# Maxima over pairs of PSUM banks, one such reduction per step, and another order on the queues of GpSimd and SyncE, in a transformer block on eight cores

## The chip, the cores and the metric

The kernel runs on the 8 cores of one Trainium2 chip. Each core computes half of one batch's tokens of a transformer block: there are 4 batches of 512 tokens, and a core owns 256 query tokens (NQ) while it computes keys and values for all 512 (N). The cores exchange nothing. The metric is the device time in microseconds of the slowest core; the launch costs a little more than the span that the profile shows.

## What is computed

```python
def _ln(x, w, b):
    m = jnp.mean(x, axis=-1, keepdims=True)
    v = jnp.mean(jnp.square(x - m), axis=-1, keepdims=True)
    return (x - m) * jax.lax.rsqrt(v + EPS) * w + b

def _attention(x, gamma_qkv, gamma_attn_out, w_qkv, b_qkv, w_proj, b_proj):
    b, n, c = x.shape
    qkv = (x @ w_qkv + b_qkv) * gamma_qkv
    qkv = qkv.reshape(b, n, 3, H, D)
    q, k, v = (qkv[:, :, 0], qkv[:, :, 1], qkv[:, :, 2])
    scale = D ** (-0.5)
    attn = jnp.einsum('bqhd,bkhd->bhqk', q, k) * scale
    attn = jax.nn.softmax(attn, axis=-1)
    out = jnp.einsum('bhqk,bkhd->bqhd', attn, v).reshape(b, n, c)
    return gamma_attn_out * (out @ w_proj + b_proj)
ada = jax.nn.silu(c) @ w_ada + b_ada
sh_msa, sc_msa, g_msa, sh_mlp, sc_mlp, g_mlp = [a[:, None, :] for a in jnp.split(ada, 6, axis=-1)]
h = _ln(x, ln1_w, ln1_b) * (1 + sc_msa) + sh_msa
x = x + gamma1 * g_msa * _attention(h, gamma_qkv, gamma_attn_out, w_qkv, b_qkv, w_proj, b_proj)
h = _ln(x, ln2_w, ln2_b) * (1 + sc_mlp) + sh_mlp
mlp = jax.nn.gelu(h @ w_fc1 + b_fc1, approximate=True) @ w_fc2 + b_fc2
x = x + gamma2 * g_mlp * mlp
```

There are 16 heads (H) of 16 channels (D); C is 256.

## The kernel before

The program writes one instruction stream per engine by hand, with semaphores between them. An engine works its stream strictly in order: a stage that waits holds up all that stands behind it on its engine, and SyncE (SP) issues its DMAs in the same way. The order of the middle part comes from one list, ORDER, which `attention_order()` builds; each engine walks the list and takes out of it the stages that concern it.

**Start.** The inputs arrive by DMA. VectorE and ScalarE normalise and scale the tokens, TensorE turns them (TURN1_BANKS). Matrix products run in the fp32r type, with each fp32 operand split into a high and a low part and three products summed; so weights and tokens need a `w_high` (a rounded copy) and a `w_low` (the rest). In the kernel before ScalarE makes all three high copies of the q, k and v weights (`weights(...)`, L696) and GpSimd (POOL) the low parts (L1030), after it has filled the blank rows of KP and QP and built `select` (L1016 to L1020).

**Projections.** The list PRELUDE runs seven units of q and k (stage project, L442 and L452), each unit followed on ScalarE by HIGH and FULL, its high and its whole value (L711). Units 0 to 3 give the rows of head group 0, which VectorE assembles (rows, L865). Units 4 and 5 (K_MID, Q_MID) hold groups 1 and 2; their low parts are made by POOL (L1038), and TensorE lays them out with selection matrices (place and place_q, L418), copied out by ScalarE and VectorE into KP and QP (L733, L738, L878). Unit 6 (KQ_LAST) holds group 3; SP moves its rows with 12 SBUF to SBUF DMAs (`move`, L335). The values are made in four parts (v, L410).

**Maxima.** The softmax subtracts each row's true maximum. For each group TensorE computes the scores once in the low-precision type (stage max, L469, one 128x512 bank of MX at a time, two banks in turn), VectorE takes each maximum with tensor_reduce (L887) and splits it into high and low halves (max_split), TensorE turns them (max_turn, L534), and ScalarE copies them out of PSUM into MR (L751). From MR, SP brings them by two small DMAs into spare rows of QP (L344; semaphore max_in[g]), where the score product subtracts them without a matmul of its own. A step that is "direct" does not need those rows: it adds the maxima from MR with a second matmul per score tile (L564), so it waits only for MR (max_copied).

**Attention loop.** 16 steps: 4 groups (g) of 4 key tiles (kt). Step s issues scores (two score banks of two heads each, L560; `exped` guards the reuse of the banks), then ScalarE's exp of both (L759), and one step later the product with the values into O (values, L579). Between them stand the rest of the maxima, at most two to four per step, by the table MAXIMA_BY, then two gate products (gate, L373, in W0 and W1), the second layer norm's shift and scale (ada, L363), and per group the copy, turn and normalisation of the output (o_copy, o_turn, o_norm). Three steps are direct: 0, 4 and 12. The scores have three banks (ST0 to ST2), the turns and the layout two (W0, W1), O one, MX two.

**Tail.** base and proj, the second norm, then the MLP (L630 and L641), and the output DMAs.

Of the kernel before, what the change touches and what calls it, by code (L numbers as in the profile page):

```python
# [26 lines left out]
G = 4  # L27
# [32 lines left out]
def attention_order():  # L60
# [6 lines left out]
    per_group = QT * GH  # L67

    def maxima(upto):
        while issued[0] < min(upto, G * per_group):  # L70
            n = issued[0]
            order.append(("max", n))
            g, i = divmod(n, per_group)
            if i == per_group - 1:
                order.append(("max_split", g))
            if i == TURN_BEHIND - 1 and g >= 2:
                order.append(("max_turn", g - 1))
            issued[0] += 1
# [6 lines left out]
    for s in range(STEPS):  # L85
        g, kt = divmod(s, TT)
        order.append(("scores", s))
        if s == LAST_TURN:
            order.append(("max_turn", G - 1))
        maxima(min(issued[0] + 2, MAXIMA_BY[min(s, len(MAXIMA_BY) - 1)]))  # L90
# [10 lines left out]
        maxima(MAXIMA_BY[min(s, len(MAXIMA_BY) - 1)])  # L101
# [7 lines left out]
def project(*units):  # L109
# [8 lines left out]
MAXIMA_BY = (12, 14, 16, 20, 22, 24, 26, 30, 32)  # L118
LAST_TURN = 10

DIRECT = {(0, 0), (1, 0), (G - 1, 0)}
TURN_BEHIND = 2
ORDER = attention_order()
# [18 lines left out]
def max_of(n):  # L142

    g, i = divmod(n, QT * GH)
    return g, i // 2 % 2, i % 2, i // 4


def block_program(nc, x, cols, rows, w_qk, w_v, w_proj, w_fc1, w_fc2, w_ada, out):
    with ExitStack() as ctx:
# [63 lines left out]
        MX = [ps("MX0"), ps("MX1")]  # L213
        ST = [ps("ST0"), ps("ST1"), ps("ST2")]
        W = [ps("W0"), ps("W1")]
        O = ps("O")
        UNIT_BANKS = [W[0], W[1], ST[2], O, ST[0], ST[1], ST[2]]
        TURN1_BANKS = [MX, ST]

        PLACE_BANKS = {1: (ST[0], W[1], ST[1]), 2: (W[0], W[1], W[0])}  # L220
        ADA_BANKS, ADA2_BANK = (O, W[0]), W[1]
        V_BANKS = [O, W[0], O, W[1]]
        ATT_BANKS = [(W[1], W[1]), (ST[0], ST[2])]
        TURN2_BANKS = [(ST[0], ST[1]), (ST[2], O)]
        FC1_BANKS = [W[0], W[1], *ST, O]
# [62 lines left out]
        def max_half(g, t, half):  # L288
            columns = ms[:, g % 2, t, :].rearrange("p (e r) -> p e r", e=2)
            return columns[:, :, half * PAIRS:(half + 1) * PAIRS]  # L290
# [10 lines left out]
        def max_of_heads(g, t):  # L301
            return nm[:, g % 2, t, :].rearrange("p (e i) -> p e i", e=2)
# [4 lines left out]
        def _(sp):  # L307
# [30 lines left out]
            for stage, *a in ORDER:  # L338
# [19 lines left out]
        def _(pe):  # L358
# [17 lines left out]
            def keep_warm(n, bank=W[1]):  # L376
# [49 lines left out]
            for stage, *a in ORDER:  # L426
                if stage == "project":
# [28 lines left out]
                if stage == "max":  # L456

                    n = a[0]
                    g, t, e, pair = max_of(n)
                    if g == 0:  # L460
                        pe.wait_ge(pair_ready, 2 * (n // 4 + 1))
# [5 lines left out]
                    if n >= 2:  # L467
                        pe.wait_ge(maxed, n - 1)
                    pe.matmul(MX[n % 2][:, :], q_rows(g, e, pair, HALF_ROWS)[:, t * P:(t + 1) * P],  # L469
                              k_rows(g, e, pair, HALF_ROWS), start=True, stop=True).then_inc(max_done, 1)  # L470
                if stage == "place":
# [3 lines left out]
                    if g == 1:  # L475
                        pe.wait_ge(low_ready[0], 1)
                        pe.wait_ge(full_ready[K_MID], 1)
                        pe.wait_ge(full_ready[1], 1)
                        pe.wait_ge(high_ready[1], 1)
                    else:  # L480
                        pe.wait_ge(max_copied, 1)
                        pe.wait_ge(v_copied, TT)
                    for slot in range(PAIRS):
                        place_halves(PLACE_BANKS[g][slot][:, :], g, K_MID, slot, N).then_inc(placed, 1)
                    if g == 1:
                        pe.wait_ge(low_ready[1], 1)
                        pe.wait_ge(full_ready[Q_MID], 1)
                        place_queries(g)
                if stage == "place_q":
                    pe.wait_ge(act_placed, 3)  # L490
                    place_queries(a[0])
                if stage == "v":
# [3 lines left out]
                    if t < 2:  # L496
                        pe.wait_ge(full_ready[3 - 3 * t], 1)
                        pe.wait_ge(high_ready[3 - 3 * t], 1)
                    elif t == 2:
                        pe.wait_ge(v_copied, 1)  # L500
                    else:
                        pe.wait_ge(dve_placed, 1)
                    values_of(t)
                if stage == "gate":
# [4 lines left out]
                    pe.wait_ge(dve_placed, 2)  # L509
                    pe.wait_ge(act_placed, 4)  # L510
                    if m == 0:
                        pe.wait_ge(max_copied, 2)
                    c0 = (G_MLP if m else G_MSA) * C
                    products(W[m][:, 0:C], lambda k: silu_wide[:, k, :],
                             lambda k: wada[:, k, c0:c0 + C]).then_inc(gate_done, 1)
                if stage == "ada":

                    pe.wait_ge(gate_raw, 2)
                    pe.wait_ge(o_normed, QT)
# [637 lines left out]
```

## Time and profile before

| what | value |
|---|---|
| median of 2 runs | 101.78 us (100.54 and 103.02) |
| profiled execution, its own time | 102.08 us |
| its span, slowest core (1) | 100.4 us; the eight cores 97.5 to 100.4 us |
| TensorE busy | 85.4 us, 85% |
| VectorE busy | 51.6 us, 51% |
| ScalarE busy | 52.6 us, 52% |
| GpSimd busy | 55.8 us, 56% |
| share of the chain that ended last | PE 61%, POOL 17%, ACT 8%, DVE 6% |

Busy is the share of the span in which the engine executes something; a matmul's end is modelled, so a busy TensorE need not be at its peak. The chain that ended last is followed back from the last instruction, at each step to what released it. The time beyond the span (102.08 against 100.4) is start and end of the launch.

### The profile page before, as it was taken

How to read it: one execution, taken by the hardware profiler on the slowest of the kernel's cores; microseconds unless marked ns; L12 is line 12 of the kernel's file. 1: busy time of each engine (PE TensorE's matmuls, PEld its weight loads, DVE VectorE, ACT ScalarE, POOL GpSimd, SP SyncE). 2: the span in 40 equal slices, each digit the busy share in tenths (PEclk: the TensorE clock that was granted, in tenths of full speed). 3: DMA queues.
4: the chain of work that ended last, by engine and by line, in shares of the span. 5: the costliest groups of instructions: out<-in, count | busy, mean ns of one | idle time of the engine just before them, and what ended most of it. 6: DMA issues, size and time to landing. Idle time of an engine off the chain costs nothing.

```text
span 100.4 us, 1733 instructions; the slowest of 8 cores (97.5 to 100.4 us)
## 1 busy us (share of the span) xinstructions
PE 85.4 (85%) x568; PEld 59.7 (60%) x568; DVE 51.6 (51%) x127; ACT 52.6 (52%) x104; POOL 55.8 (56%) x121
## 2 busy tenths in 40 slices
PE   3997993599599967969997995999997999799990
PEld 3986960575368934436453573443442688799980
DVE  0458197206992266797509948820010258936511
ACT  5065399247513996352325634146579628579600
POOL 6989999990070089995029999999980000000000
PEclk9999999669999999996559999555599999999999
DMA  2789999989700012210000000000000000000003
GB/s 60 139 164 291 288 276 301 304 257 275 276 4 3 0 48 85 76 35 3 0 0 3 0 3 0 0 7 0 3 0 0 0 7 0 0 0 0 0 7 105
DMA packets 5016, 7.58 MB, mean 76 GB/s; under 512 B 624, under 2 KB 3920, under 8 KB 5008
## 3 DMA queue, kind: packets, MB, share of 16 engines
q1 hardware_dynamic: 5008, 7.47, 26.0%
q8 instruction: 5, 0.08, 0.4%
q14 instruction: 3, 0.02, 0.1%
HBM read 6.59 MB, written 0.26 MB: 68 GB/s over the span
## 4 chain that ended last, share of the span: by engine, by line
PE 61%; POOL 17%; ACT 8%; DVE 6%; issue 4%; POOLq 0%; DVEq 0%
PE O L579 9%; PE MX L469 8%; PE ST L560 6%; PE MX L641 6%; PE ST L452 5%; DVE nm L887 3%; ACT PB L759 3%; PE W L630 3%; PE W L373 3%; POOL w_low L1030 3%; PE W L379 3%; POOL place L1013 3%; POOL H2H L1013 2%; PE ST L630 2%; PE O L452 2%
## 5 line engine op out<-in xcount | busy, mean ns | idle before, releaser
L887 DVE TENSOR_REDUCE nm<-MX 128x1 f32<-128x512 f32 x32 | 20.7, 684 | 13.5 <-PE MX L469 13.1
L759 ACT ACTIVATE PB<-ST 128x512 f32<-128x512 f32 x32 | 17.4, 600 | 12.7 <-PE ST L560 9.6
L469 PE MATMUL MX<-KP,QP 64*128 64x512 f32 x32 | 11.8, 511 | 3.2 <-DVE nm L887 1.6
L579 PE MATMUL O<-PB,VA 128*32 128x256 f32 x128 | 12.9, 482 | 0.9 <-ACT PB L759 0.7
L379 PE MATMUL W<-ident 128*128 128x128 f32 x74 | 10.6, 305 | 1.6 <-POOL ident L974 1.6
L379 PEld LDWEIGHTS W<-ident 128*128 128x128 f32 x74 | 10.1, 219 | 1.7 <-POOL ident L974 1.6
L560 PEld LDWEIGHTS ST<-QP,KP 64*128 64x128 f32 (+1 forms) x64 | 6.9, 231 | 6.2 <-issue 6.0
L560 PE MATMUL ST<-QP,KP 64*128 64x256 f32 (+1 forms) x64 | 10.5, 382 | 0.0
L469 PEld LDWEIGHTS MX<-KP,QP 64*128 64x128 f32 x32 | 5.0, 205 | 7.1 <-issue 4.6
L1038 POOL TENSOR_TENSOR w_low<-FULL,UH 128x512 fp32r<-128x512 f32 (+1 forms) x3 | 3.3, 1098 | 10.6 <-ACT FULL L711 5.8
L452 PE MATMUL ST<-w_high 128*128 128x256 f32 (+1 forms) x16 | 5.5, 391 | 2.8 <-POOL w_low L1030 2.8
L912 DVE RECIPROCAL rden<-W 128x8 f32<-128x8 f32 x4 | 0.8, 204 | 12.9 <-PE W L593 12.9
L1080 POOL TENSOR_TENSOR w_low<-w,w_high 128x256 fp32r<-128x256 f32 x8 | 5.8, 730 | 0.6
L641 PE MATMUL MX<-w_high,UH 128*128 128x256 f32 x32 | 6.2, 282 | 0.0
L452 PEld LDWEIGHTS ST<-w_high 128*128 128x128 f32 x16 | 3.3, 221 | 4.3 <-issue 4.0
L579 PEld LDWEIGHTS O<-PB,VA 128*32 128x32 f32 x128 | 2.8, 119 | 5.2 <-issue 2.9
L1078 POOL TENSOR_TENSOR w<-w,gate 128x256 f32<-128x256 f32 x8 | 5.8, 730 | 0.0
L1055 POOL TENSOR_TENSOR w_low<-w,w_high 128x256 fp32r<-128x256 f32 x8 | 5.6, 727 | 0.2
L1030 POOL TENSOR_TENSOR w_low<-wqk,w_high 128x128 fp32r<-128x128 f32 x10 | 5.3, 565 | 0.0
L953 DVE TENSOR_TENSOR UH<-U,UH 128x256 fp32r<-128x256 f32 x8 | 3.4, 426 | 3.5 <-ACT U L788 3.5
L678 ACT ACT_TABLE_LOAD x4 | 5.1, 1283 | 0.1
L641 PEld LDWEIGHTS MX<-w_high,UH 128*128 128x128 f32 x32 | 5.1, 189 | 0.0
(184 smaller groups left out, 184.1 us busy)
## 6 DMA issues: line engine op xcount, KB each, us to landing
wada<-in_w_ada SPq DMA_DIRECT2D x1, 1024.0 KB, 12.8
w<-in_w_fc SPq DMA_DIRECT2D x2, 512.0 KB, 15.7
w<-in_w_fc SPq DMA_DIRECT2D x1, 1024.0 KB, 18.6
RW<-in_rows SPq DMA_DIRECT2D x1, 896.0 KB, 14.6
X<-in_x SPq DMA_DIRECT2D x4, 128.0 KB, 3.3
wada<-in_w_ada SPq DMA_DIRECT2D x2, 256.0 KB, 5.2
wqk<-in_w_qk SPq DMA_DIRECT2D x1, 512.0 KB, 8.0
wqk<-in_w_qk SPq DMA_DIRECT2D x1, 384.0 KB, 8.4
```

What stands on the lines that cost most here:

```text
L379: pe.matmul(bank[:, 0:P], ident[:, :], ident[:, :], start=True, stop=True)
L452: mm = pe.matmul(bank, wh[w][:, k, cols], HTH[:, h, k, 0:n], start=(part == 0 and k == 0), stop=(part == 2 and k == KT - 1))
L469: pe.matmul(MX[n % 2][:, :], q_rows(g, e, pair, HALF_ROWS)[:, t * P:(t + 1) * P], k_rows(g, e, pair, HALF_ROWS), start=True, stop=True).th ...
L560: mm = pe.matmul(bank, k_rows(g, e, pair, rows_used)[:, kt * P:(kt + 1) * P], q_rows(g, e, pair, rows_used), start=True, stop=not direct)
L579: mm = pe.matmul(O[VW * j:VW * (j + 1), 0:NQ], VA[:, kt, head_of(g, e, pair), :], PB[:, s % 2, PAIRS * e + pair, :], start=(kt == 0), stop ...
L641: mm = pe.matmul(MX[t][:, 0:C], UH[:, h, m, t * P:(t + 1) * P], (w2_high, w2_low)[w][:, m, :], start=(m == 0 and part == 0), stop=(m == FT ...
L759: act.activation(PB[:, s % 2, PAIRS * e:PAIRS * (e + 1), :].rearrange("p j n -> p (j n)"), ST[u % 3][:, :], ACT.Exp).then_inc(exped, 1)
L887: dve.tensor_reduce(nm[:, g % 2, t, c:c + 1], MX[n % 2][:, :], AX.X, ALU.max, negate=True).then_inc(maxed, 1)
L1030: ins = pool.tensor_tensor(wh[1][:, k, own], src[:, k, c:c + P], wh[0][:, k, own].bitcast(F32), ALU.subtract)
L1055: ins = pool.tensor_tensor(w1_low[:, k, c:c + C], w1[:, k, c:c + C], w1_high[:, k, c:c + C].bitcast(F32), ALU.subtract)
L1078: link(pool.tensor_tensor(w2[:, m, :], w2[:, m, :], gate2[:, :], ALU.mult))
L1080: ins = pool.tensor_tensor(w2_low[:, m, :], w2[:, m, :], w2_high[:, m, :].bitcast(F32), ALU.subtract)
```

## The change

- PSUM: MX becomes one tile of four banks, ST keeps two banks instead of three, W one instead of two. Everything that used W0, W1 or ST2 gets another bank.
- A max stage is now a pair: two matmuls (e = 0 and 1) into two neighbouring banks, and one tensor_reduce over both (128x1024 in, 128x2 out). There are 16 such stages instead of 32. The two copies and two subtractions of max_split become one of each.
- The loop issues one pair per step (two in step 0), up to step 10; from step 12 on the scores use two free MX banks beside ST (LATE_STEP).
- The direct steps are now kt 0 and 1 of every group: eight instead of three.
- ScalarE's high copies of the weights of units 4 to 6 and of the values go to POOL, in tiles of 128x128, and POOL does all weights before it fills the blank rows and builds `select`.
- PRELUDE is reordered: both v parts stand before place, place_q(1) is a stage of its own, unit 6 comes after them, and the stage `take` is gone: ScalarE takes unit 6, and SP moves its rows, where unit 6 is projected.

```diff
-PRELUDE = (*project(0), ("rows", 0), *project(1), ("rows", 1), *project(2), *project(3), 2, ("rows", 2),
-           *project(K_MID), 2, ("rows", 3), ("full", K_MID), *project(Q_MID), 2, ("v", 0), 2, ("v", 1),
-           *project(KQ_LAST), ("place", 1), ("max_turn", 0), ("place_rows", 1), ("take", KQ_LAST), ("v", 2), ("v", 3))
-BESIDE = {0: (("place", 2), ("place_rows", 2), ("place_q", 2)), 4: (("gate", 0),), 5: (("gate", 1),), 7: (("ada", 1),)}
-DIRECT = {(0, 0), (1, 0), (G - 1, 0)}
+PRELUDE = (*project(0), ("rows", 0), *project(1), ("rows", 1), *project(2), *project(3), 1, ("rows", 2),
+           *project(K_MID), ("full", K_MID), 1, ("rows", 3), *project(Q_MID), ("v", 0), ("v", 1), 1,
+           ("place", 1), ("place_q", 1), 1, *project(KQ_LAST), ("max_turn", 0), ("place_rows", 1), ("v", 2), ("v", 3))
+BESIDE = {0: (("place", 2),), 1: (("place_k", 2), ("place_rows", 2)), 2: (("place_q", 2),),
+          4: (("gate", 0),), 5: (("gate", 1),), 7: (("ada", 1),)}
+DIRECT = {(g, kt) for g in range(G) for kt in range(2)}
+LATE_STEP = G * QT * PAIRS - TT
...
-                if stage == "take":
+                if (stage, *a) == ("project", KQ_LAST, KT - 1):
                     sp.wait_ge(rows_blank, 1)
...
-                    pe.matmul(MX[n % 2][:, :], q_rows(g, e, pair, HALF_ROWS)[:, t * P:(t + 1) * P],
-                              k_rows(g, e, pair, HALF_ROWS), start=True, stop=True).then_inc(max_done, 1)
+                    for e in range(2):
+                        mm = pe.matmul(MX[2 * (n % 2) + e], q_rows(g, e, pair, HALF_ROWS)[:, t * P:(t + 1) * P],
+                                       k_rows(g, e, pair, HALF_ROWS), start=True, stop=True)
+                    mm.then_inc(max_done, 1)
...
-                        if u >= 3:
-                            pe.wait_ge(exped, u - 2)
+                        if u >= 2:
+                            pe.wait_ge(exped, u - 1 if u < 2 * LATE_STEP + 2 else u - 3)
...
-                    dve.tensor_reduce(nm[:, g % 2, t, c:c + 1], MX[n % 2][:, :], AX.X, ALU.max,
+                    both = mx[:, 2 * (n % 2) * N:2 * (n % 2 + 1) * N].rearrange("p (e n) -> p e n", e=2)
+                    dve.tensor_reduce(nm[:, g % 2, t, pair:GH:PAIRS], both, AX.X, ALU.max,
```

On SP's queue, the place behind the input DMAs reads as follows in the kernel before. QP<-MR are the maxima of group 0; the others are the rows of unit 6 (UH holds the high parts, w_low the low parts).

```order
13 L344 DMA QP<-MR 2x2x256 [waits max_copied]
14 L344 DMA QP<-MR 2x2x256
15 L335 DMA KP<-UH 16x2x512 [waits high6,rows_blank]
16 L335 DMA KP<-UH 16x2x512 x3
17 L335 DMA QP<-UH 16x2x256 [waits high6]
18 L335 DMA QP<-UH 16x2x256 x3
19 L335 DMA KP<-w_low 16x2x512 [waits low6]
20 L335 DMA KP<-w_low 16x2x512
21 L335 DMA QP<-w_low 16x2x256 [waits low6]
22 L335 DMA QP<-w_low 16x2x256
```

And in the changed kernel:

```order
13 L335 DMA KP<-UH 16x2x512 [waits high6,rows_blank]
14 L335 DMA KP<-UH 16x2x512 x3
15 L335 DMA QP<-UH 16x2x256 [waits high6]
16 L335 DMA QP<-UH 16x2x256 x3
17 L335 DMA KP<-w_low 16x2x512 [waits low6]
18 L335 DMA KP<-w_low 16x2x512
19 L335 DMA QP<-w_low 16x2x256 [waits low6]
20 L335 DMA QP<-w_low 16x2x256
21 L344 DMA QP<-MR 2x2x256 [waits max_copied]
22 L344 DMA QP<-MR 2x2x256
```

The two DMAs of the maxima of group 0 have moved from ahead of the 12 row moves to behind them.

On POOL, the place between its selection matrices (H2H) and the low parts of units 4 to 6 (w_low<-FULL,UH), in the kernel before:

```order
29 L1013 CAST H2H<-ident 128x2x16 x12
30 L1016 MEMSET KP 128x1024
31 L1017 MEMSET QP 128x512
32 L1018 TENSOR_TENSOR chosen<-ident 128x4
33 L1020 TENSOR_TENSOR select<-chosen 128x256 [waits pool_step]
34 L1030 TENSOR_TENSOR w_low<-wqk,w_high 128x128 [waits weights_high]
35 L1030 TENSOR_TENSOR w_low<-wqk,w_high 128x128 x3
36 L1030 TENSOR_TENSOR w_low<-wqk,w_high 128x128 [waits weights_high]
37 L1030 TENSOR_TENSOR w_low<-wqk,w_high 128x128 x5
38 L1030 TENSOR_TENSOR w_low<-wv,w_high 128x128 [waits weights_high]
39 L1030 TENSOR_TENSOR w_low<-wv,w_high 128x128 x3
```

And in the changed kernel:

```order
30 L1027 TENSOR_TENSOR w_low<-wqk,w_high 128x128 [waits weights_high]
31 L1027 TENSOR_TENSOR w_low<-wqk,w_high 128x128 x3
32 L1023 CAST w_high<-wqk 128x128 [waits wqk_in]
33 L1023 CAST w_high<-wqk 128x128 x5
34 L1027 TENSOR_TENSOR w_low<-wqk,w_high 128x128 [waits weights_high]
35 L1027 TENSOR_TENSOR w_low<-wqk,w_high 128x128 x5
36 L1023 CAST w_high<-wv 128x128 [waits wv_in]
37 L1023 CAST w_high<-wv 128x128 x3
38 L1027 TENSOR_TENSOR w_low<-wv,w_high 128x128 [waits weights_high]
39 L1027 TENSOR_TENSOR w_low<-wv,w_high 128x128 x3
40 L1030 MEMSET KP 128x1024
41 L1031 MEMSET QP 128x512
```

The weights have moved ahead of the fills, and ten casts have come in from ScalarE.

On TensorE, from the end of step 0 to the scores of step 1 in the kernel before (MX<-KP,QP are maxima, W<-UH,H2H is the layout of group 2, ST<-QP,KP are scores):

```order
83 L469 MATMUL MX<-KP,QP 128x512 [waits maxed,rows_by_dve,rows_by_act] x2
84 L418 MATMUL W<-UH,H2H 128x512 [waits v_copied,max_copied,place_ready]
85 L418 MATMUL W<-w_low,H2H 128x512
86 L418 MATMUL W<-UH,H2H 128x512
87 L418 MATMUL W<-w_low,H2H 128x512
88 L418 MATMUL W<-UH,H2H 128x256 [waits rows_by_act]
89 L418 MATMUL W<-w_low,H2H 128x256
90 L418 MATMUL W<-UH,H2H 128x256
91 L418 MATMUL W<-w_low,H2H 128x256
92 L469 MATMUL MX<-KP,QP 128x512 [waits maxed,rows_by_dve,rows_by_act] x2
93 L560 MATMUL ST<-QP,KP 128x256 [waits max_in0,high6,full6]
94 L560 MATMUL ST<-QP,KP 128x256
```

And in the changed kernel from the maxima of step 1 to the scores of step 2 (O<-PB,VA are the values):

```order
103 L472 MATMUL MX<-KP,QP 128x512 [waits maxed,rows_by_dve,rows_by_act]
104 L472 MATMUL MX<-KP,QP 128x512
105 L585 MATMUL O<-PB,VA 32x256 [waits v_copied,ones_ready,exped]
106 L585 MATMUL O<-PB,VA 32x256 x3
107 L418 MATMUL W<-UH,H2H 128x512 [waits rows_by_act]
108 L418 MATMUL W<-w_low,H2H 128x512
109 L566 MATMUL ST<-QP,KP 128x256 [waits exped,max_in0]
110 L566 MATMUL ST<-QP,KP 128x256
```

The first scores that wait for the DMAs of the maxima (max_in0) are those of step 2; in the kernel before they are those of step 1, and the whole layout of group 2 stands ahead of them.

## Rows read from the trace of the kernel before

**Rows 1.** Profile page: TensorE clock granted in 40 slices of the span, tenths

```profile
PEclk9999999669999999996559999555599999999999
```

**Rows 2.** Cores: span and mean granted TensorE clock

```profile
core 1: 100.4 us, clock 0.898
core 2: 97.5 us, clock 0.930
```

**Rows 3.** Timeline of POOL: start, busy us, engine, line, operation, idle before

```profile
12.92 0.95 POOL L1016 MEMSET KP<- 128x1024 f32 x1
...
15.84 5.29 POOL L1030 TENSOR_TENSOR w_low<-wqk,w_high 128x128 fp32r<-128x128 f32 x10
21.09 1.70 POOL L1030 TENSOR_TENSOR w_low<-wv,w_high 128x128 fp32r<-128x128 f32 x4
27.66 1.97 POOL L1038 TENSOR_TENSOR w_low<-FULL,UH 128x512 fp32r<-128x512 f32 x2 [4.86 <-DVE FULL L871]
...
37.32 1.43 POOL L1052 CAST w_high<-w 128x256 fp32r<-128x256 f32 x4
```

**Rows 4.** Timeline of ScalarE: high copy of the first weights

```profile
13.46 0.63 ACT L696 ACTIVATE w_high<-wqk 128x512 fp32r<-128x512 f32 x1
```

**Rows 5.** Line 1030 alone: duration ns min/median/max, first and last start

```profile
L1030 POOL TENSOR_TENSOR w_low<-wqk,w_high x10: 450/458/926, 15.8 to 20.7; 128x128 fp32r<-128x128 f32 x10
```

**Rows 6.** Timeline of TensorE, prelude and step 0

```profile
18.78 0.55 PE L452 MATMUL ST<-w_high 128*128 128x256 f32 x1 [2.77 <-POOL w_low L1030]
...
34.63 0.40 PE L560 MATMUL ST<-QP,KP 48*128 48x256 f32 x2
...
35.21 0.41 PE L469 MATMUL MX<-KP,QP 64*128 64x512 f32 x2
```

**Rows 7.** Chain that ended last: start us, length us, what

```profile
27.48 0.91 PE O L410 x6
...
30.30 1.37 PE ST L452 x6
31.66 0.46 PE ST L418 x2
...
33.97 0.67 ACT UH L711
...
56.31 0.57 PE O L579 x8
```

**Rows 8.** Profile page: VectorE's maxima, count, busy, mean ns, idle before

```profile
L887 DVE TENSOR_REDUCE nm<-MX 128x1 f32<-128x512 f32 x32 | 20.7, 684 | 13.5 <-PE MX L469 13.1
```

**Rows 9.** Timeline of SP's queue: start, us until the last is issued

```profile
33.99 1.45 SPq L344 DMA_DIRECT2D QP<-MR  x2
35.57 2.48 SPq L335 DMA_DIRECT2D KP<-UH  x4
38.09 2.43 SPq L335 DMA_DIRECT2D QP<-UH  x4
40.56 1.19 SPq L335 DMA_DIRECT2D KP<-w_low  x2
```

**Rows 10.** View of the DMA issues: count, KB each, median us to landing

```profile
QP<-UH SPq DMA_DIRECT2D x4, 32.0 KB, 2.0
```

**Rows 11.** Timeline of TensorE in the loop: steps 2 and 3, gate, ada, base

```profile
41.15 0.51 PE L560 MATMUL ST<-QP,KP 64*128 64x256 f32 x4
...
42.48 0.51 PE L560 MATMUL ST<-QP,KP 64*128 64x256 f32 x4
...
53.17 1.13 PE L373 MATMUL W<-wada,silu_wide 128*128 128x256 f32 x4
54.87 0.41 PE L593 MATMUL W<-ident,OS 128*128 128x128 f32 x2 [0.57 <-ACT gate L745]
...
58.54 1.95 PE L363 MATMUL W<-silu,wada 128*128 128x1 f32 x16
...
78.42 0.70 PE L600 MATMUL MX<-XB,ident 128*128 128x256 f32 x2
```

More of the change, by code:

```diff
@@ L66, in attention_order @@
     issued = [0]
-    per_group = QT * GH
     def maxima(upto):
[L70 to L74, printed above, removed]
+        while issued[0] < min(upto, G * QT * PAIRS):
+            order.append(("max", issued[0]))
+            g, i = divmod(issued[0], QT * PAIRS)
+            if i == QT * PAIRS - 1:
                 order.append(("max_split", g))
-            if i == TURN_BEHIND - 1 and g >= 2:
-                order.append(("max_turn", g - 1))
             issued[0] += 1
@@ L87, in attention_order @@
         order.append(("scores", s))
-        if s == LAST_TURN:
-            order.append(("max_turn", G - 1))
-        maxima(min(issued[0] + 2, MAXIMA_BY[min(s, len(MAXIMA_BY) - 1)]))
+        if kt == TT - 1 and g < G - 1:
+            order.append(("max_turn", g + 1))
+        maxima(issued[0] + 1)
         if s >= 1:
@@ L100, in attention_order @@
             order.append(("a_turn", 0))
-        maxima(MAXIMA_BY[min(s, len(MAXIMA_BY) - 1)])
+        maxima(s + 2 + QT * PAIRS)
     order.append(("values", STEPS - 1))
@@ L211, in block_program @@
         warm = sb("warm", [P, 1])
[L213 to L225, printed above, removed]
+        mx = ps("MX", (P, 4 * N))
+        MX = [mx[:, b * N:(b + 1) * N] for b in range(4)]
+        ST = [ps("ST0"), ps("ST1")]
+        W, O = ps("W"), ps("O")
+        LATE_BANKS = [*ST, *MX[2:]]
+        UNIT_BANKS = [W, ST[0], ST[1], O, W, ST[0], O]
+        TURN1_BANKS = [MX[0:2], MX[2:4]]
+        PLACE_BANKS = {1: (W, ST[0], ST[1]), 2: (W, W, W)}
+        ADA_BANKS, ADA2_BANK = (O, ST[1]), W
+        V_BANKS = [ST[1], O, ST[1], O]
+        ATT_BANKS = [(W, W), (ST[0], MX[2])]
+        TURN2_BANKS = [(ST[0], ST[1]), (MX[2], O)]
+        FC1_BANKS = [W, MX[3], ST[0], ST[1], MX[2], O]
         QKV = (UNITS - HALVED) * P
@@ L374, in products, with keep_warm @@
                 return mm
-            def keep_warm(n, bank=W[1]):
+            def keep_warm(n, bank=W):
                 for _ in range(n):
@@ L720, in _ @@
             for stage, *a in ORDER:
-                if (stage, *a) == ("rows", 1):
-                    weights(wv_in, wv[:, :, :], QKV)
-                if stage == "take" or stage == "project" and a[1] == KT - 1 and a[0] != KQ_LAST:
+                if stage == "project" and a[1] == KT - 1:
                     u = a[0]
@@ L734, in _ @@
                                    bias=spare[:, 0:1]).then_inc(act_placed, 1)
-                if (stage, *a) in (("place", 1), ("place_q", 2)):
+                if stage == "place_q":
                     g = a[0]
@@ L1015, in _ @@
                         ins.then_inc(place_ready, 1)
+            for i, (src, first, landed) in enumerate(((wqk[:, :, HALVED * P:K_MID * P], 0, None),
+                                                      (wqk[:, :, K_MID * P:UNITS * P], (K_MID - HALVED) * P, wqk_in),
+                                                      (wv[:, :, :], QKV, wv_in))):
+                own = [(k, slice(first + c, first + c + P), c) for k in range(KT) for c in range(0, src.shape[-1], P)]
+                if landed is not None:
+                    pool.wait_ge(landed, 16)
+                    for k, to, c in own:
+                        ins = pool.tensor_copy(wh[0][:, k, to], src[:, k, c:c + P])
+                    ins.then_inc(weights_high, 1)
+                pool.wait_ge(weights_high, i + 1)
+                for k, to, c in own:
+                    ins = pool.tensor_tensor(wh[1][:, k, to], src[:, k, c:c + P], wh[0][:, k, to].bitcast(F32),
+                                             ALU.subtract)
+                ins.then_inc(weights_low, 1)
             pool.memset(KP[:, 3 * PAIRS:SLOTS, :].bitcast(F32), 1.0)
```

142 lines of the change are left out of this document (65 added, 77 removed).

## The prediction, made before the changed kernel ran

> **What bounds the kernel now.** I read the cores first. The slowest has a span of 100.4 us at a mean granted clock of 0.898, the fastest 97.5 us at 0.930 [rows 2]. A core is granted either full clock (2.4 GHz) or half (1.2 GHz), so a mean of 0.898 is 2 x 0.102 x 100.4 = 20.5 us at half clock, and 0.930 is 13.7 us. The reader should see the ratio: 6.8 us more at half clock cost 2.9 us of span, **0.43 us for each us at half clock**. The slices of the page show where they lie on core 1: about 17.5 to 22, 45 to 52.5 and 63 to 73 us [rows 1]; the last two hold 17 us together.
>
> Then the timelines, by stage. TensorE's first high and low product starts at 18.78, after 2.77 us of waiting for POOL's low weights; step 0 starts at 34.63 [rows 6], step 2 at 41.15, and the products behind the attention (base) at 78.42 [rows 11]. From there to the end of the span are 22.0 us, which the change leaves as they are. TensorE is the bound of the loop: the chain is 61% PE, and VectorE's 32 maxima, 684 ns each, were idle 13.5 us before them, nearly all for TensorE [rows 8]. So what counts is when step 2 can start, how much TensorE has to do from there, and the clock at which it does it.
>
> **The change, part by part. POOL first.** Its order is now: low parts of the first weights, ten casts and ten low parts, then the fills. It can begin when ScalarE's high copy is there, 13.46 + 0.63 = 14.1 [rows 4], not at 15.84 behind the fills [rows 3].
> - The first four low parts took 2.76 us before (15.84 to TensorE's release, about 18.6). A single one takes 458 ns mostly, 926 at the worst [rows 5], and VectorE splits the tokens at the same time. It does so in the new place as well, so I keep 2.76: done at 16.9, and the first product starts some 1.8 us earlier. All four at 458 would give 0.9 us less.
> - Ten casts of 128x128 are nowhere in the trace. A cast of 128x256 takes 1.43/4 = 0.36 [rows 3]; bounds 0.18 (half of it) and 0.36 each, I take 0.27: 2.7 us in all (1.8 to 3.6).
> - The other ten low parts: 18.6 to 22.8, 4.2 us. The fills and `select`: 12.92 to 15.84, 2.9 us [rows 3].
> - Sum: 14.1 + 2.76 + 2.7 + 4.2 + 2.9 = 26.7. Then the low part of unit 4, two thirds of the 1.97 us for two [rows 3], to 28.0; unit 5 to 28.7.
>
> So POOL, which idled 4.86 us before that step, no longer does, and the low part comes at the same time as before (27.66 + 1.3 = 29.0) or 1 us earlier. TensorE reaches place(1) before it and waits there: it is late for nothing else, as both v parts stand ahead. From 28.05 on: two layouts of keys and one of queries at 0.46 to 0.49 [rows 7] to 29.45, a pair of maxima 0.41 [rows 6] to 29.85, unit 6 at 1.37 to 31.2, and ScalarE's high copy of it, 0.67 [rows 7], ready at 32.0. It was 34.64 before.
>
> On the low parts that slow down, the Trainium skill (SBUF — State Buffer, Who interferes with whom) says that a VectorE instruction with two SBUF inputs and a GpSimd one that reads SBUF exclude each other. The trace agrees, with the 926 against 458 ns. If the casts met such subtractions throughout, the sum by that rule would be 2 to 3 us later; after the tokens are split, VectorE has only the four sums of rows (L865) of that kind in this part.
>
> **SP.** This is the part I weigh most. SP now issues the 12 row moves of unit 6 before the two DMAs that bring the maxima of group 0 [rows 9]. The moves take 2.48 + 2.43 + 1.19 + 1.19 us, with the gaps 7.4 (each of the two w_low pairs takes 1.19). From 32.0 that is 39.4. The low half of them needs POOL's low part of unit 6, ready near 33.5, needed at 37: no wait. The first DMA of the maxima takes 0.73, the second starts at 40.15, and lands some 2 us later (2.0 for the nearest, a move of 32 KB; theirs has 4 KB and no figure [rows 10]; bounds 1.4 and 2.5). So step 2 can start at **42.2**.
>
> When would TensorE be there? Unit 6 ends at 31.2; the turn of the maxima waits for the reduction of a pair (at most 2 x 0.684 = 1.37, [rows 8]) and the split, to 31.8; turn 0.25, two v parts of 0.91 [rows 7]: 33.9, 0.7 us ahead of before. Steps 0 and 1, direct, cost 0.58 each [rows 6] plus three pairs of maxima, two layouts, values and some 0.6 us of waits for VectorE, 4.0 us: 37.9. So TensorE stands idle for **4.3 us**, behind it the next pair of maxima, hence VectorE, and the exps. In the kernel before the two DMAs went at 33.99 and had landed before step 1. Having two direct steps covers one step more, not a queue 7.4 us long. Step 2 is thus 1.05 us later than before (41.15), although everything ahead of it was earlier.
>
> **The loop from step 2.** A step takes 1.33 us at full clock (41.15 to 42.48, [rows 11]): scores 0.35, pair 0.41, values 0.57 [rows 7]. 14 steps are 18.6; the later ones have no maxima, but ScalarE's exps and the end fill the place. Six of them are direct, 0.58 instead of 0.35: 1.4. Two gates 2.2, ada 1.95, three output turns 1.1 with their wait of 0.57 [rows 11], three turns of maxima 1.1, queries' layout 0.5, one last turn 0.4. The turn of the maxima now stands right behind the last pair of its group, so TensorE waits there for one reduction and the split: 0.5 once and 0.9 twice, 2.3. Sum **30.1 us**. Before: 78.42 - 41.15 = 37.3 us, less 0.43 x 17 at full clock: 30.0. The work is the same; VectorE's saving per pair (two of 684 ns to perhaps 1.2 us) lies under TensorE's, and the two score banks suffice, since exp of one bank ends before that bank's next turn in a step of 1.33. The ScalarE copies that went to POOL lie under POOL's wait.
>
> **The clock.** After a stall of 4.3 us I expect half clock on every core, since after 2.77 us it fell too [rows 1, 6]. A stretch like the earlier one of 7 us, of which some 1.5 us fall into the stall and cost nothing, and one like that after ada (10 us), make 15.5 us: 6.7 us.
>
> On this the Trainium skill (TensorE: Matmul & The Clock Gate, Why this matters for your kernels) advises against idle gaps of TensorE between bursts of matmuls; the change makes one of 4.3 us. By that rule the first stretch is certain; the rows alone make it likely.
>
> **Sum.** 42.2 + 30.0 + 6.7 = 78.9 for base, + 22.0 = 100.9 span, + 1.7 (102.08 against the span of 100.4) = **102.6 us**. The profiled execution before took 102.08, the median of the two runs is 101.78: 0.5 to 0.8% slower, no change that could be told, since some 2% is what this kernel's times can tell.
>
> **The rivals.**
> - Faster: the second long stretch at half clock stays away. It came behind ada, which ran from 58.54 to 60.5 [rows 11]; before, the order puts up to four single maxima around it, each of which waits until VectorE frees a bank, now one pair. Against it: ada itself keeps the array almost empty for 1.95 us, and it remains. With 6 us at half clock: 42.2 + 30.0 + 2.6 + 22.0 + 1.7 = 98.5 us.
> - Slower: the clock falls ahead of place(1). TensorE now waits there for POOL's low part until 28, after waits for POOL from 16.0 (18.78 - 2.77) to 17 and again until 21 (16.9 + 1.6 + 2.5). At half clock the 3.15 us from place to unit 6 take up to double, and they stand straight ahead of SP's moves: step 2 at 45.2, total 105.6 us; with overlap of matmuls, 105.0. It decides if the clock falls before about 29 us; the same comes if the casts take 0.36 and meet VectorE.
> - The stall is not there: the DMAs of the maxima are not late, or step 2 waits for something earlier. Step 2 at 37.9: 98.3 us. Against it stands SP's order, in which every number is from a row.
>
> **How the numbers follow.** My case 0.46, half clock ahead of place 0.25, second stretch away 0.20, no stall 0.07; 0.02 for others. The likeliest gives 102.6, its own range 101 to 104. The range is 98.4 to 105.6: it takes in most of each other case; the unknown costs (casts 0.9 us, landing 0.6) lie within. Faster by over 2% (under 99.7): 0.27. Slower by over 2% (over 103.8): 0.25 and a little of my own, 0.27. Within: 0.46.
>
> **What would show it.** SP: the 12 moves from about 32 to 39.4, then QP<-MR. TensorE: an idle time of about 4 us ahead of the scores of step 2, step 2 at 42.2, step 0 near 33.9. POOL: no idle time between 14.1 and 28, casts at 0.27. Base at about 79, 22 us from it to the end. Clock: a half stretch that starts in the stall, and one after ada. The prediction is wrong if step 2 starts under 40, if the sum from step 2 to base less 0.43 x the half clock is not near 30, or if the slowest core keeps full clock after ada.

## The result, and the profile after

| what | before | after |
|---|---|---|
| median | 103.03 us (10 runs, 100.54 to 109.48) | 106.18 us (11 runs, 104.89 to 108.59) |
| profiled execution | 102.08 us | 105.03 us |
| spans of the eight cores | 97.5 to 100.4 us | 101.2 to 103.3 us |

The ratio after to before is **1.031**, 95% interval 1.018 to 1.044: slower, though the interval leaves it just open whether by more than 2%, where 102.6 us and no change that could be told were forecast. In some executions the cores of one die show a lower clock and are slower, so a ratio with an interval compares undisturbed executions alone, and where there were too few of them the medians of all stand, without an interval. Of the cores of the changed kernel, the slowest is 7:

```profile
core 5: 102.0 us, clock 0.916
core 6: 102.6 us, clock 0.900
core 7: 103.3 us, clock 0.868
```

POOL's timeline, to be read against [rows 3]:

```profile
13.97 2.59 POOL L1027 TENSOR_TENSOR w_low<-wqk,w_high 128x128 fp32r<-128x128 f32 x4 [1.01 <-ACT w_high L703]
16.52 2.14 POOL L1023 CAST w_high<-wqk 128x128 fp32r<-128x128 f32 x6
18.74 2.70 POOL L1027 TENSOR_TENSOR w_low<-wqk,w_high 128x128 fp32r<-128x128 f32 x6
21.39 1.00 POOL L1023 CAST w_high<-wv 128x128 fp32r<-128x128 f32 x4
22.47 1.70 POOL L1027 TENSOR_TENSOR w_low<-wv,w_high 128x128 fp32r<-128x128 f32 x4
...
26.33 2.50 POOL L1041 TENSOR_TENSOR w_low<-FULL,UH 128x512 fp32r<-128x512 f32 x2
```

It stands idle for no more than 0.1 us at a time between 14 and 28.8 us. The ten casts took 3.1 us (2.7 forecast), the fills with `select` 2.2 instead of 2.9. SP's queue, against [rows 9]:

```profile
32.81 2.54 SPq L335 DMA_DIRECT2D KP<-UH  x4
35.39 2.43 SPq L335 DMA_DIRECT2D QP<-UH  x4
37.86 1.19 SPq L335 DMA_DIRECT2D KP<-w_low  x2
39.10 1.19 SPq L335 DMA_DIRECT2D QP<-w_low  x2
40.34 32.01 SPq L344 DMA_DIRECT2D QP<-MR  x8
```

The 12 moves take 7.5 us and the maxima of group 0 go at 40.34 (the view joins all eight DMAs of maxima, those of the later groups too, into one line; each group has two). On the eight cores the moves start at 32.8 to 33.6 and take 7.5 to 8.4 us. TensorE's timeline (start, busy, what, and in brackets the idle time before and what ended it) shows who waits for that, and where the loop ends:

```profile
38.26 0.39 PE L418 MATMUL W<-w_low,H2H 128*128 128x512 f32 x1
42.90 0.67 PE L566 MATMUL ST<-QP,KP 64*128 64x256 f32 x4 [4.25 <-DMA QP<-MR]
...
81.38 0.70 PE L607 MATMUL MX<-XB,ident 128*128 128x256 f32 x2
```

TensorE stands still for 4.25 us ahead of step 2, on the other cores for 4.3 to 5.0. The chain that ended last (start, length, what) now runs through this queue; the row moves (SPq L335) are 7% of it, and were no part of it before. Their end:

```profile
40.34 0.73 SPq L344
41.06 0.05 issue
41.12 1.74 DMA QP<-MR
42.85 0.04 issue
42.90 0.67 PE ST L566 x4
```

The page's clock slices and its row of the maxima, against [rows 1] and [rows 8]:

```profile
PEclk9999999985999999859999965555555899999999
L891 DVE TENSOR_REDUCE nm<-MX 128x2 f32<-128x1024 f32 x16 | 19.4, 1222 | 18.6 <-PE MX L472 18.5
```

A reduction over two banks takes 1.22 us against 2 x 0.684, and VectorE has more idle time before it, not less: it waits for TensorE.

Since one core's clock is partly chance, the table below takes the median of the eight cores of each profiled execution. "Step 2" is the start of the third group of scores, "base" that of the products behind the attention; "half clock" is 2 x (1 - mean granted clock) x the time from step 2 to base; "loop at full clock" is that time less 0.43 us for each us of half clock, the price from [rows 2]. The profile gives the clock of a stretch in hundredths, so the last two columns hold to about 0.2 us.

| kernel | place(1) | step 0 | step 2 | base | span | half clock | loop at full clock |
|---|---|---|---|---|---|---|---|
| before | 31.6 | 34.8 | 41.3 | 76.3 | 98.3 | 10.4 | 29.9 |
| after | 28.5 | 34.8 | 43.6 | 80.4 | 102.4 | 16.2 | 29.9 |
| maxima's DMAs first | 28.2 | 34.5 | 38.5 | 70.9 | 92.9 | 3.2 | 30.6 |
| before, moves first | 31.6 | 34.8 | 47.2 | 81.5 | 103.4 | 12.3 | 28.6 |
| 36 matmuls in the stall | 28.3 | 34.6 | 46.7 | 80.1 | 102.1 | 6.7 | 30.5 |
| 18 matmuls in the stall | 28.4 | 34.7 | 44.0 | 77.2 | 99.2 | 6.7 | 30.5 |
| two reductions a pair | 28.7 | 34.9 | 43.3 | 80.3 | 102.2 | 15.4 | 30.0 |
| DMAs first, two max banks | 28.4 | 34.7 | 41.2 | 76.7 | 98.6 | 10.6 | 30.7 |
| DMAs first, three direct steps | 28.4 | 34.7 | 38.7 | 72.3 | 94.3 | 6.7 | 30.8 |
| DMAs first, copies on ScalarE | 26.0 | 32.3 | 36.4 | 69.1 | 91.0 | 4.9 | 30.5 |
| DMAs first, again | 28.3 | 34.5 | 38.6 | 71.8 | 93.8 | 6.7 | 30.6 |
| with copies on ScalarE, again | 26.0 | 32.3 | 36.4 | 69.5 | 91.5 | 6.7 | 30.5 |
| and rows before maxima | 25.5 | 31.8 | 35.8 | 68.5 | 90.4 | 4.9 | 30.6 |
| before, fills last | 28.6 | 31.7 | 38.2 | 72.5 | 94.4 | 10.3 | 30.0 |

The last column is the same for the kernel before and the changed one; on the eight cores of the kernel before, with 5.9 to 17.1 us of half clock, it runs from 29.4 to 30.3, so the price taken from two cores holds there. From base to the end are 21.9 us in all of them. So at base the changed kernel is 4.1 us late: 2.3 us were lost up to step 2 and 1.8 us behind it, where it spent 5.8 us more at half clock and had no more work.

### The profile page after: what moved, and what is told of

Read it like the earlier page. It is cut to its first block, busy times and chain, and to the rows that moved or that the text cites. A ratio compares the mean times of both kernels' runs of the same rounds, so it can differ in the third digit from the quotient of the medians.

```text
span 103.3 us, 1740 instructions; the slowest of 8 cores (101.2 to 103.3 us)
## 1 busy us (share of the span) xinstructions
PE 87.6 (85%) x588; PEld 61.1 (59%) x588; DVE 47.1 (46%) x103; ACT 51.8 (50%) x102; POOL 58.7 (57%) x131
## 4 chain that ended last, share of the span: by engine, by line
PE 62%; SPq 10%; POOL 7%; DMA 7%; DVE 5%; ACT 4%; issue 3%; DVEq 0%
PE O L585 10%; SPq L335 7%; PE MX L648 6%; PE ST L566 5%; POOL w_low L1027 5%; DMA wada<-in_w_ada 5%; PE MX L472 5%; PE W L379 3%; DVE nm L891 2%; PE W L363 2%; PE MX L637 2%; PE W L373 2%; POOL w_high L1023 2%; PE W L454 2%; PE W L600 2%
## 5 line engine op out<-in xcount | busy, mean ns | idle before, releaser
L891 DVE TENSOR_REDUCE nm<-MX 128x2 f32<-128x1024 f32 x16 | 19.4, 1222 | 18.6 <-PE MX L472 18.5
L763 ACT ACTIVATE PB<-ST 128x512 f32<-128x512 f32 x28 | 15.2, 594 | 18.8 <-PE ST L566 10.8
L585 PE MATMUL O<-PB,VA 128*32 128x256 f32 x128 | 14.2, 528 | 0.2 <-ACT PB L763 0.2
L566 PE MATMUL ST<-QP,KP 48*128 48x256 f32 (+1 forms) x56 | 10.8, 413 | 4.3 <-DMA QP<-MR 4.2
L566 PEld LDWEIGHTS ST<-QP,KP 48*128 48x128 f32 (+1 forms) x56 | 7.0, 248 | 9.7 <-DMA QP<-MR 4.7
L472 PE MATMUL MX<-KP,QP 64*128 64x512 f32 x32 | 8.5, 517 | 0.0
L1041 POOL TENSOR_TENSOR w_low<-FULL,UH 128x512 fp32r<-128x512 f32 (+1 forms) x3 | 3.8, 1275 | 4.6 <-ACT FULL L717 4.6
L472 PEld LDWEIGHTS MX<-KP,QP 64*128 64x128 f32 x32 | 3.8, 227 | 2.0 <-issue 1.7
L570 PE MATMUL ST<-MR,select 64*128 64x256 f32 x28 | 4.8, 337 | 0.0
L1064 POOL TENSOR_TENSOR gate<-gate,RW 128x256 f32<-128x256 f32 x1 | 0.7, 733 | 6.8 <-ACT gate L749 6.8
```

Of the source, the lines that this page charges most:

```text
L472: mm = pe.matmul(MX[2 * (n % 2) + e], q_rows(g, e, pair, HALF_ROWS)[:, t * P:(t + 1) * P], k_rows(g, e, pair, HALF_ROWS), start=True, stop ...
L566: mm = pe.matmul(bank, k_rows(g, e, pair, rows_used)[:, kt * P:(kt + 1) * P], q_rows(g, e, pair, rows_used), start=True, stop=not direct)
L585: mm = pe.matmul(O[VW * j:VW * (j + 1), 0:NQ], VA[:, kt, head_of(g, e, pair), :], PB[:, s % 2, PAIRS * e + pair, :], start=(kt == 0), stop ...
L763: act.activation(PB[:, s % 2, PAIRS * e:PAIRS * (e + 1), :].rearrange("p j n -> p (j n)"), score_bank(u)[:, :], ACT.Exp).then_inc(exped, 1)
L891: dve.tensor_reduce(nm[:, g % 2, t, pair:GH:PAIRS], both, AX.X, ALU.max, negate=True).then_inc(maxed, 1)
```

## The experiments

### The order on SP's queue

```diff
-                if (stage, *a) == ("project", KQ_LAST, KT - 1):
+                if (stage, *a) == ("max_turn", 0):
                     sp.wait_ge(rows_blank, 1)
```

It stands in SP's part of the changed kernel, behind the two DMAs of the maxima.

> The changed kernel with one edit: SP issues the two DMAs of group 0's maxima ahead of the 12 row moves, as the kernel before does. Theory 1 (SP's queue is the loss): the DMAs go at about 33.3 us and land by 36, so TensorE has no idle time ahead of the scores of step 2; step 2 starts at 38.7 us instead of 43.6 (median core), and with the stall the first stretch at half clock goes too, so half clock from step 2 to base falls from 16 to about 10 us, worth 0.43 x 6 = 2.6 us. Time about 7 us under the changed kernel, some 99 us, ratio to the kernel before 0.96. Theory 2 (the stall hid other waits: POOL's casts, one bank for turns, two banks for scores): another wait takes its place, step 2 or the loop comes out later, and at most half of the 4.9 us comes back; ratio 1.00 to 1.02.

Measured: 95.78 us (4 runs, 95.75 to 96.23) beside 103.6 for the kernel before. A second time:

> The kernel with only the maxima's DMAs first, once more, beside the two that follow on one chip: 95.8 us and ratio 0.93 to the kernel before, as in its first run; step 2 at 38.5 us.

96.41 us, **ratio 0.925**, interval 0.917 to 0.933. TensorE's timeline of the first of the two has the same layout row ahead of step 2, and no wait:

```profile
38.17 0.39 PE L418 MATMUL W<-w_low,H2H 128*128 128x512 f32 x1
38.49 0.51 PE L566 MATMUL ST<-QP,KP 64*128 64x256 f32 x4
```

and SP's queue there:

```profile
33.62 1.45 SPq L344 DMA_DIRECT2D QP<-MR  x2
35.19 2.48 SPq L335 DMA_DIRECT2D KP<-UH  x4
```

Step 2 came at 38.5, as expected (38.7). The gain on the changed kernel, about 10 us, was larger than the 7 expected: half clock fell to 3.2 and 6.7 us in the two executions, where I had kept the 10 us that follow ada in the kernel before. Theory 2 falls, as nothing took the stall's place. One line of the change, which put the row moves ahead of the maxima on SP's queue, hid an improvement of 7.5%.

The converse, the kernel before with the moves first (its block `take` stands ahead of the block `max_turn` of SP and fires at max_turn 0):

```diff
+                if (stage, *a) == ("max_turn", 0):
+                    sp.wait_ge(rows_blank, 1)
+                    ...
                 if stage == "max_turn":
...
-                if stage == "take":
-                    sp.wait_ge(rows_blank, 1)
-                    ...
```

> The kernel before with one edit: SP issues the 12 row moves of unit 6 ahead of the two DMAs of group 0's maxima. Theory 1: the high part of unit 6 is ready at 34.64 us, the moves take 7.4, the DMAs land 2.7 us later, so the scores of step 1 start at about 44.8 us instead of 38.55: 6 us later, with an idle time of TensorE of the same length and half clock behind it (2 us more); ratio to the kernel before 1.06 to 1.08. Theory 2 (the queue order is a small part, the rest of the change costs the time): ratio under 1.03.

107.38 us against 103.6 for the kernel before, 1.036 by the medians (4 and 7 runs, no interval). TensorE, slowest core:

```profile
46.81 0.80 PE L560 MATMUL ST<-QP,KP 64*128 64x256 f32 x4 [6.37 <-DMA QP<-MR]
```

The stall is there and step 2 comes 6.0 us later, as expected; half clock rose by only 1.9 us, worth 0.8, and the rest of the loop was 1.3 us shorter. So the time was under the expected 1.06: the mechanism was seen, its price was over-estimated. With a stall ahead of step 1, reductions in flight finish under it, and later waits for VectorE shrink: behind step 2 TensorE idled 0.4 to 1.0 us for it, in the kernel before 1.3 to 1.8.

### What the stall costs: idle time and the clock behind it

```diff
+                    if s == 2:
+                        pe.wait_ge(exped, 3)
+                        keep_warm(36, ST[0])
                     if direct:
                         pe.wait_ge(max_copied, g + 1)
```

> The changed kernel with 36 matmuls of 128x128 on the identity added ahead of the wait for the maxima's DMA of step 2, into a score bank that is written next; at 0.11 us each they fill 4 us of the stall and lie under it. Theory 1 (the stall costs twice, once as idle time, once by half clock behind it): step 2 stays at 43.6 us, the clock stays full behind it, half clock from step 2 to base falls from 16 to about 10 us or less; 2.6 us off the changed kernel, ratio to the kernel before about 1.00. Rival (the half clock after step 2 has to do with the loop's own work, not with the stall): half clock stays at 16 us and the ratio at 1.03.

106.06 us. The clock stayed full behind step 2, as theory 1 has it, but the matmuls took twice what I had put, as a fp32 matmul counts as two in the trace (x72). Core 1:

```profile
38.50 8.20 PE L379 MATMUL ST<-ident 128*128 128x128 f32 x72
46.63 0.51 PE L569 MATMUL ST<-QP,KP 64*128 64x256 f32 x4
```

They outlast the stall by 3 us, which gave back what the clock had won. So once more with 18:

> The changed kernel with 18 identity matmuls in the stall ahead of step 2 instead of the 36 that took 8.2 us (0.228 us each): 4.1 us, the length of the stall. Theory 1 (the stall costs as idle time and again as half clock): step 2 at 43.6 us as in the changed kernel (median core), half clock from step 2 to base near the 6.7 us of the run with 36 matmuls instead of 16, so base some 4 us earlier, 76.5; ratio to the kernel before near 0.99. Rival (TensorE's work ahead of step 2 only shifted the half clock): base stays at 80.

103.43 us, ratio 1.014 (0.988 to 1.040), which does not decide by itself. The trace does (core 2, the slowest):

```profile
39.06 4.18 PE L379 MATMUL ST<-ident 128*128 128x128 f32 x36
44.54 0.51 PE L569 MATMUL ST<-QP,KP 64*128 64x256 f32 x4 [1.30 <-DMA QP<-MR]
```

TensorE still waits for the same DMA, step 2 is even 0.4 us later (44.0), yet base comes 3.2 us earlier. The stretch from 43 to 57 us of core 1 in the changed kernel (columns: length; busy us of PE, PEld, DVE, ACT, POOL; granted clock; DMA share; GB/s):

```profile
43.00:57.00 14.00, 13.66 (x78) 7.16 (x78) 5.24 (x6) 5.99 (x13) 3.84 (x6) 0.60 0.01 2
57.00:82.00 25.00, 22.41 (x195) 12.69 (x196) 10.59 (x25) 15.17 (x30) 19.53 (x31) 0.93 0.01 2
```

and of core 1 with the 18 matmuls:

```profile
43.00:57.00 14.00, 11.48 (x98) 6.34 (x98) 7.75 (x12) 8.13 (x17) 6.95 (x10) 1.00 0.00 1
57.00:82.00 25.00, 23.30 (x202) 14.69 (x202) 10.70 (x31) 14.53 (x29) 16.03 (x27) 0.93 0.01 2
```

In the first stretch 14 x 2 x 0.40 = 11.2 us at half clock became none, and none of the eight cores of this run has any there; the second did not change on this core. So the stall cost twice: some 5 us as idle time (step 2 at 43.6 in the changed kernel, at 38.5 and 38.6 with the DMAs first) and some 3.2 to 3.6 us as half clock in the loop behind it.

### What the rest of the change is worth

**Two reductions per pair** instead of one over two banks:

```diff
-                    dve.tensor_reduce(nm[:, g % 2, t, pair:GH:PAIRS], both, AX.X, ALU.max,
-                                      negate=True).then_inc(maxed, 1)
+                    for e in range(2):
+                        c = PAIRS * e + pair
+                        ins = dve.tensor_reduce(nm[:, g % 2, t, c:c + 1], MX[2 * (n % 2) + e], AX.X, ALU.max,
+                                                negate=True)
+                    ins.then_inc(maxed, 1)
```

> The changed kernel with two reductions of 128x512 per pair in place of one of 128x1024, all else the same. Theory 1: VectorE needs 0.1 us more per pair and lies under TensorE, so the ratio to the kernel before stays at 1.03 as for the changed kernel, with step 2 at 43.6 us. Rival (the single reduction over two banks is what costs, since both banks come free only at its end): this kernel is faster than the changed one by over 1%.

104.89 us beside 103.6, 1.012 by the medians of 4 and 7 runs. By the time alone this cannot be told from the changed kernel's 1.031. The cores are the same within 0.3 us at each mark (table), so the form of the reduction decides nothing. **Two banks instead of four** for the pairs, on the kernel with the DMAs first:

```diff
-                    if n >= 2:
-                        pe.wait_ge(maxed, n - 1)
+                    if n >= 1:
+                        pe.wait_ge(maxed, n)
-                        mm = pe.matmul(MX[2 * (n % 2) + e], ...
+                        mm = pe.matmul(MX[e], ...
...
-                    both = mx[:, 2 * (n % 2) * N:2 * (n % 2 + 1) * N].rearrange("p (e n) -> p e n", e=2)
+                    both = mx[:, 0:2 * N].rearrange("p (e n) -> p e n", e=2)
```

> The kernel with the maxima's DMAs first, but the pairs of maxima use two banks instead of four, so each pair's matmuls wait for the reduction of the pair before. If the four banks carry the gain of the part before step 2 and of the loop: from step 0 to step 2 two such waits add 1.5 to 2 us (4.05 before), and in the loop at full clock a pair's reduction (1.22) and its matmuls (0.41) follow each other, 1.7 to 1.8 us a step against 1.33 to 1.6, 2 to 3 us over the loop; with the new gaps more half clock. Ratio to the kernel before 0.96 to 0.99. Rival (one pair per step needs no second pair of banks, since the reduction ends before the next step's pair anyway): ratio stays 0.93.

101.42 us, ratio 0.992 (0.981 to 1.003): most of the gain is gone. TensorE's timeline, its slowest core:

```profile
38.05 0.50 PE L472 MATMUL MX<-KP,QP 64*128 64x512 f32 x2 [0.76 <-DVE nm L891]
39.96 0.49 PE L472 MATMUL MX<-KP,QP 64*128 64x512 f32 x2 [0.85 <-DVE nm L891]
```

The part from step 0 to step 2 is 6.5 us at the median, as in the kernel before, not 4.05, and half clock is back at 10.6. The loop at full clock did not grow by the 2 to 3 us I had expected, only by 0.1, and by 0.5 on the two cores that had just 3.4 us of half clock: there, one pair a step leaves time. So the four banks pay between steps 0 and 2, where three pairs stand close together, and through the clock.

**Three direct steps** instead of eight:

```diff
-DIRECT = {(g, kt) for g in range(G) for kt in range(2)}
+DIRECT = {(0, 0), (1, 0), (G - 1, 0)}
```

> The kernel with the maxima's DMAs first, but with the three direct steps of the kernel before (0, 4, 12). Step 1 then waits for the DMAs of group 0, issued at about 33.3 and landed by 36, reached at 36.4: no wait or 0.3 us. Steps 5, 9 and 13 wait for theirs, 2.8 us behind MR's copy, of which the step's own work covers 1.5 to 2.6 us: 0 to 1 us each; against that five direct steps less, 0.2 us each. Theory: within 1% of the same kernel with eight direct steps (ratio to before 0.92 to 0.94). Rival: direct steps carry the gain, then this one is over 2% slower than it.

97.59 us, ratio 0.946 (0.921 to 0.970); step 2 at 38.7 and the loop at 30.8 us, each 0.1 to 0.2 us more. The intervals overlap with those above; by the marks the direct steps are worth a few tenths of a us. **The high copies on ScalarE**, as in the kernel before, again with the DMAs first:

```diff
+            weights(wqk_in, wqk[:, :, K_MID * P:UNITS * P], (K_MID - HALVED) * P)
...
+                if (stage, *a) == ("rows", 1):
+                    weights(wv_in, wv[:, :, :], QKV)
...
-                if landed is not None:
-                    pool.wait_ge(landed, 16)
-                    for k, to, c in own:
-                        ins = pool.tensor_copy(wh[0][:, k, to], src[:, k, c:c + P])
-                    ins.then_inc(weights_high, 1)
```

> The kernel with the maxima's DMAs first, and with the high copies of the weights of units 4 to 6 and of the values on ScalarE again, as in the kernel before; POOL makes only the low parts, 3.1 us less work (the ten casts took 2.14 and 1.00 us). If POOL sets the start of place(1): it comes 3 us earlier (25.2 instead of 28.2 us), step 2 as well (35.5 instead of 38.5), ratio to the kernel before about 0.90. Rival (ScalarE's copies delay its high and whole values of units 0 to 3, and these or TensorE's own work set the start): less than 1 us comes back, ratio 0.92 to 0.93.

95.41 us, ratio 0.935 (0.926 to 0.943); place(1) 2.2 us earlier instead of 3. In its profiled execution core 6 had 13.5 us of half clock, the others 3.2 to 6.7, so the time did not show it. Hence a second measurement, beside the kernel it is compared with:

> The maxima's DMAs first and the copies on ScalarE, once more. Step 2 was 2.15 us earlier than in the kernel above (36.4 against 38.5) and the median core's span 1.85 us shorter, yet its time was only 0.4 us lower, where the slowest core had 13.5 us at half clock in place of 6.7. Theory: the earlier start is real and the single core's clock was chance, so over more rounds it is 1 to 2 us faster than the kernel above (94 us, ratio 0.91 to 0.92). Rival: the copies on ScalarE bring the long stretch at half clock in most executions, then both are alike.

94.7 us, **ratio 0.903** (0.894 to 0.911), against 0.925 (0.917 to 0.933) on the same chip. So the casts on POOL were a loss of some 2 us. No run takes them out of the changed kernel as it was; as SP's moves there wait for unit 6, which follows place(1), the stall would start earlier with them, and the loss should be in its time too. One edit further:

```diff
-           *project(K_MID), ("full", K_MID), 1, ("rows", 3), *project(Q_MID), ("v", 0), ("v", 1), 1,
+           *project(K_MID), ("full", K_MID), ("rows", 3), 1, *project(Q_MID), ("v", 0), ("v", 1), 1,
```

> The kernel with both edits, and with the rows of unit 3 on VectorE ahead of the second pair's reduction. In that kernel TensorE waited 1.36 us for those rows ahead of the third pair of maxima, just before place(1). If nothing else is late there, place(1) and step 2 come about 1 us earlier (25.0 and 35.4 us), ratio 0.01 lower. Rival: POOL's low part of unit 4, done at about 25, is what place(1) waits for then, and less than 0.5 us comes back.

95.1 us (93.12 to 96.95, no interval): place(1) 0.5 us earlier, the time cannot be told from the kernel above. The rival held: 0.5 us came back, and on core 0 POOL starts its low parts of units 4 and 5 at 24.11 (1.95 us for the two) and place(1) comes at 25.47, about where the first of them ends. Last, of the kernel before, only the **fills behind the weights** on POOL:

> The kernel before with one edit on POOL: the fills and select behind the low parts of the weights, as the changed kernel has it, the copies still on ScalarE. If POOL sets the pace of the prelude there, the first product starts at 16.9 us instead of 18.78 and place(1) and step 0 come 1.5 to 2 us earlier (33 us for step 0), ratio 0.98. Rival (TensorE's own order with the VectorE waits sets the start of step 0): step 0 stays within 0.5 us of 34.7 and the ratio at 1.00.

99.88 us beside 103.75, 0.963 by the medians of 7 and 11 runs. Step 0 came 3.05 us earlier, more than the 1.5 to 2 expected, half clock as before. TensorE in it (compare the wait of 2.77 at 18.78 in [rows 6]):

```profile
16.93 0.36 PE L452 MATMUL ST<-w_high 128*128 128x256 f32 x1 [0.89 <-POOL w_low L1023]
```

## Why the prediction was wrong, point by point

- **POOL.** Right: fills after weights, casts 3.1 us (2.7 put), place(1) at 28.5 (28.05 put). What I did not see is that it was a good edit, partly spoilt by the casts: alone, in the kernel before, it is worth 3 us at step 0.
- **SP's queue.** Right in mechanism, short in size. The stall is 4.25 us on the slowest core, 4.3 forecast, but step 2 came at 42.9 there and at 43.6 on the median core, where 42.2 was put: the moves start at 32.8 to 33.6, not 32.0, and take up to 8.4 us, not 7.4. That is 0.7 us of the miss on the slowest core and 1.4 on the median one. The rival "no stall" is out. Its price, 98.3, was itself too high: it kept the 5.5 us of half clock that the prediction puts behind the stall, worth 2.4 us. Without them it is 95.9, and the kernel with the DMAs first took 95.8.
- **The loop.** Right: 29.9 us at full clock on the median core against 30.1 counted and 30.0 before.
- **The clock: the step that failed.** I put 15.5 us of half clock, worth 6.7 us, for the core that sets the time, and took both stretches from core 1 of one execution. The slowest core of the changed kernel had 23.9: 3.4 us behind the stall (5.5 put) and 20.5 us on end behind ada (10 put). From step 2 to base it took 38.5 us where 36.7 was put, 1.8 us more; at 0.43 it would have been 3.6, but so long a stretch costs less than that. On the other cores the stall's stretch was some 10 us (six of them, 0.60 to 0.68 over 14 us) and the one after ada 3.5 to 7 (six of them).
- **From one execution to the median.** 102.6 + 0.7 (step 2) + 1.8 (clock) gives the 105.0 of the profiled execution, which lies inside the range. The median is 1.15 us higher. The launch's share is no part of that, with 1.7 us in every execution, as put. The span of the slowest core is: in nine of the eleven executions behind the median at least one core had a mean clock of 0.87 or less, and they took 105.4 us or more; the two without such a core took 104.9 and 105.0. In the profiled execution the core with 0.868 was by chance the one that reached step 2 first, at 42.9; on a core that reaches it at 43.6 the same clock makes the longer time, which is argued from the marks, as only that execution has a trace.
- **Why slower, and not the same.** For the median core the sum of 15.5 is near the measured 16.2, but the median core of the kernel before had 10.4, not core 1's 17: an increase of 5.8 us where I had put a decrease of 1.5. With step 2 later by 2.3 us instead of 1.05, this is the difference between "no change" and 3%.
- **The rivals.** "Slower" came near the measured time with its 105.6, but by luck, as its mechanism cost little: the clock fell ahead of place(1) on four cores, between 22 and 26.5 us, and was back by place(1), and step 0 came some 0.4 us later on these than on the others. "Second stretch away" came half true in the changed kernel (6.8 us on the median core, but 20.5 on the slowest) and more so once the stall was gone (3.2 to 6.7 us).

The Trainium skill's advice (TensorE: Matmul & The Clock Gate, Why this matters for your kernels) against idle gaps between bursts of matmuls, cited ahead of the run, is borne out: with the gap 10 us at half clock behind it, with the gap filled none.

## What to carry to other kernels

When a list or a planner is rearranged, read each queue's order anew, DMA queues first: an issue of 0.6 us looks free, twelve of them ahead of a small transfer that the next step needs are not. A stall of the tensor engine is paid twice, as idle time and as half clock in the work behind it. Size the second part over all cores of the profile: the typical core tells what a change does to it, and the worst of the eight sets the time. And a change of several parts that comes out slower may hold good ones: undoing one at a time turned 1.03 into 0.90.

## What the runs showed of the hardware

- One us more at half clock cost 0.43 us of this loop, not 0.5 or 1, on the eight cores of the kernel before (5.9 to 17.1 us of half clock). In one long stretch it cost less: in the second execution with the maxima's DMAs first, core 6 spent 13.7 us on end at half clock and took 34.9 us from step 2 to base, core 0 with 6.8 us took 33.4, so 0.22 us for each us more. The slowest core of the changed kernel, with 20.5 us on end, came out 1.8 us cheaper than 0.43 gives (28.2 in place of 30 at full clock).
- With idle time of 4.2 to 5.0 us the clock fell on all eight cores, and TensorE stayed at 1.2 GHz for 10 us or more on six of them, though on core 1 it was busy 13.66 of 14 us there. After 2.1 us of idle time at 19.5 in the same kernel it fell on four.
- `select`, 128x256 on POOL, took 1.14 us on six cores of the kernel before, where VectorE's subtraction of two SBUF operands had begun 0.02 to 0.03 us ahead of it, and 0.61 us on the two where POOL began first. In the changed kernel it took 0.61 on all eight, begun beside a reduction of PSUM (on core 6 another operation on PSUM); where VectorE's addition of two SBUF operands then began under it, that one took 1.02 us (core 1, at 26.25) in place of 0.68. In the kernel before with the fills last it stands at 23.37, started with such an addition of VectorE's (23.36, 0.68 us), and takes 1.14 again. The Trainium skill (SBUF — State Buffer, Who interferes with whom) says that additions of two SBUF operands contend with a GpSimd read and that reductions do not; the trace agrees.
